# A selective scan's weighted states turned back by accumulating transposes, its output by channels in the same stage, and the norm of the second half carried into the next sublayer

## The diff under test

The weighted states are turned back to channels on the partitions as they are summed: four f32 transposes that accumulate in PSUM stand in the place of one product with the identity, and `ss_acc` holds one channel tile each, over 512 tokens. The gate input `zs` is made by channels too, and the skip term is one 512-column product per channel tile. The gates of the first half come together, after all its sums. The gated output then needs no transposes; the output product, the residual sum, the statistics and the norm of the first four tiles move into the scan's stage (`Finish`), the first four projections between the last transposes and sums. The next sublayer's stage takes the norm of the other four tiles at its head (`Carry`), and the stages `turned_out` and `layer_norm` go.

```diff
-def L1_attn(g, W):
+def L1_attn(g, W, weights):
     with ExitStack() as ctx:
         sb, pb = places(g, ctx)
-        xc, zs = sb("xc", [P, 4, TOK]), sb("zs", [P, NT, 512])
+        xc, zs = sb("xc", [P, 4, TOK]), sb("zs", [P, 4, TOK])
         delta, dx = sb("delta", [P, 4, TOK]), sb("dx", [P, 4, TOK])
         bct = sb("bct", [P, NT, 32])
         rows = RowsAhead(g, ctx)
         scan_inputs(g, W, xc, zs, delta, dx, bct, rows)
-        selective_scan(g, W, delta, dx, xc, rows, bct, zs)
-        turned_out(g, zs, W("wout", 4))
...
         ht = [pb(f"ss_ht{i}", [P, HT]) for i in range(2)]
         acc = [pb(f"ss_acc{i}", [P, HT]) for i in range(4)]
         with stage(g, "ss_aexp ss_aneg ss_zeroed ss_skips ss_decayed ss_input ss_state ss_turned ss_weighted "
-                      "ss_summed ss_gated") as (
-                block, aexp, aneg, zeroed, skips, decayed, input_ready, state, turned, weighted, summed, gated):
+                      "ss_summed ss_gated " + Finish.NAMES) as (
+                block, aexp, aneg, zeroed, skips, decayed, input_ready, state, turned, weighted, summed, gated, *sems):
+            fin = Finish(g, ctx, sems, [x[:].rearrange("p b t -> p (b t)") for x in decay], ht)
             order = [(hf, n, m) for hf in range(2) for n in range(NS) for m in range(CT)]
             @block.sync
...
                 for c in range(2, rows.chunks):
                     sp.wait_ge(input_ready, rows.NEACH * CT * (c - 1))
                     rows.read(c)
+                if weights_at is not None:
+                    sp.wait_ge(g.weights_in, weights_at)
             @block.gpsimd
             def _(pool):
...
                         decays(i + 1)
                     if i >= LAG + 1:
                         weights(i - LAG - 1)
+                fin.root(0)
+                fin.store(0)
             @block.tensor
             def _(pe):
...
                                                    g.ident)
                     last.then_inc(turned, 1)
-                def skip_of(hf, t):
-                    for m in range(CT):
-                        nc.tensor.matmul(acc[t][:, m * P:m * P + P], xc[:, m, hf * HT + t * P:hf * HT + t * P + P],
-                                         skip[:, m, :], start=(m == 0), stop=False)
+                def skip_of(hf, m):
+                    nc.tensor.matmul(acc[m][:, :], skip[:, m, :], xc[:, m, hf * HT:hf * HT + HT], start=True, stop=False)
                 def sums(k):
                     hf, n, t = order[k]
-                    if hf == 1 and n == 0:
-                        pe.wait_ge(gated, t + 1)
-                        skip_of(hf, t)
                     pe.wait_ge(weighted, k + 1)
-                    nc.tensor.matmul(acc[t][:, :], g.ident, hc[k % 3][:, :], start=False,
-                                     stop=(n == NS - 1)).then_inc(summed, 1)
+                    for m in range(CT):
+                        last = nc.tensor.matmul(acc[m][:, t * P:t * P + P], hc[k % 3][:, m * P:m * P + P], g.ident,
+                                                is_transpose=True, start=False, stop=(n == NS - 1 and t == CT - 1))
+                    last.then_inc(summed, 1)
+
+                def project(t):
+                    fin.multiply(t, lambda k: zs[:, k, t * P:t * P + P], wout)
                 pe.wait_ge(skips, CT)
-                for t in range(CT):
-                    skip_of(0, t)
+                for m in range(CT):
+                    skip_of(0, m)
                 for i in range(U + LAG + 2):
                     if LAG <= i < U + LAG:
                         turns(i - LAG)
+                    if i == U // 2 + LAG + 2:
+                        for m in range(CT):
+                            pe.wait_ge(gated, m + 1)
+                            skip_of(1, m)
                     if i >= LAG + 2:
                         sums(i - LAG - 2)
+                    if i == U + 1:
+                        project(0)
+                        project(1)
+                    if i == U + 3:
+                        project(2)
+                    if i == U + 4:
+                        project(3)
+                for m in range(CT):
+                    pe.wait_ge(gated, CT + m + 1)
+                for t in range(4, NT):
+                    project(t)
+                fin.turn(0)
             @block.vector
             def _(dve):
-                def gate(hf, t):
-                    dve.wait_ge(summed, U // 2 * hf + U // 2 - CT + t + 1)
-                    y = zs[:, 4 * hf + t, :]
-                    nc.vector.tensor_tensor(y, acc[t][:, :], y, ALU.mult).then_inc(gated, 1)
+                def gate(hf, m):
+                    dve.wait_ge(summed, U // 2 * hf + U // 2)
+                    y = zs[:, m, hf * HT:hf * HT + HT]
+                    nc.vector.tensor_tensor(y, acc[m][:, :], y, ALU.mult).then_inc(gated, 1)
                 for x in decay:
                     nc.vector.memset(x[:], 0.0).then_inc(zeroed, 1)
...
                     nc.vector.tensor_tensor_scan(h[group % 2][:, m, :], decay[i % 2][:].rearrange("p b t -> p (b t)"),
                                                  u_in[i % 3][:, :], 0.0, ALU.mult, ALU.add).then_inc(state, 1)
-                    if hf == 1 and n == 1:
-                        gate(0, m)
-                for t in range(CT):
-                    gate(1, t)
-                dve.wait_ge(gated, 2 * CT)
+                    if i == U // 2 + LAG + 1:
+                        for c in range(CT):
+                            gate(0, c)
+                for t in range(3):
+                    fin.add(t)
+                    if t >= 1:
+                        fin.observe(t - 1)
+                for m in range(CT):
+                    gate(1, m)
+                fin.add(3)
+                fin.observe(2)
+                fin.observe(3)
+                fin.variance(0)
+                for t in range(4, NT):
+                    fin.add(t)
+                    if t == 5:
+                        fin.normalise(0)
+                    if t >= 5:
+                        fin.observe(t - 1)
+                fin.observe(NT - 1)
...
         quarters = [(b, c, t) for b in range(B) for c in range(2) for t in range(2)]
         with stage(g, "bc_projected bc_copied bc_squared bc_reduced bc_mean bc_root bc_inverse bc_ones bc_zeroed bc_v_ready "
                       "bc_v_stored bc_kchain bc_qchain bc_kmade bc_qmade bc_landed_00 bc_landed_01 bc_landed_10 bc_landed_11 "
-                      "bc_scored bc_exp bc_used bc_out_stored bc_out_turned bc_recip bc_normed " + Finish.NAMES) as (
+                      "bc_scored bc_exp bc_used bc_out_stored bc_out_turned bc_recip bc_normed " + Carry.NAMES + " " +
+                      Finish.NAMES) as (
                 block, projected, copied, squared, reduced, mean, root, inverse, ones_made, zeroed, v_ready,
                 v_stored, kchain, qchain, kmade, qmade, landed_00, landed_01, landed_10, landed_11,
                 scored, exped, used, out_stored, out_turned, recip, normed, *sems):
-            fin = Finish(g, ctx, sems, [], [sc[0], sc[1]])
+            carry = Carry(g, sems[0:6], [po[0][:, :], po[1][:, :]])
+            fin = Finish(g, ctx, sems[6:], [], [sc[0], sc[1]])
             landed = ((landed_00, landed_01), (landed_10, landed_11))
             def item(n):
...
             def _(pe):
                 for n in range(2 * NT):
                     project(n)
+                    if n in (3, 4, 5, 6):
+                        carry.turn(n - 3)
+                    if n == 8:
+                        pe.wait_ge(carry.stored, 4)
                 project_values(0)
                 project_values(1)
                 for i in range(G + 2):
...
                     act.wait_ge(mean, k)
                     nc.scalar.activation(rs[:, part, :], rs[:, part, :], ACT.Sqrt).then_inc(root, 1)
+                carry.root()
                 for n in range(2 * NT):
                     take(n)
+                    if n in (3, 4, 5, 6):
+                        carry.store(n - 3)
                     if n == 4:
                         root_of(slice(0, 4), 1)
                 root_of(slice(4, 2 * NT), 2)
...
                         for t in range(2 * b, 2 * b + 2):
                             fin.observe(t)
-                for i in range(2):
-                    nc.vector.memset(po[i][:, :], 0.0).then_inc(zeroed, 1)
+                carry.variance()
+                carry.normalise()
                 for n in range(2 * NT):
                     reduce(n)
                     if n == 3:
...
                 query_terms(2)
                 invert(slice(4, 8), 2)
                 query_terms(3)
+                dve.wait_ge(carry.stored, 4)
+                for i in range(2):
+                    nc.vector.memset(po[i][:, :], 0.0).then_inc(zeroed, 1)
                 for i in range(G + 3):
                     if 2 <= i < G + 2:
                         store_out(i - 2)
...
-def turned_out(g, y, w):
```

(15 more changed lines are left out.)

## The computation

```python
x_conv = silu(causal_conv(x))                    # x, z = split(in_proj(h)); 512 channels each
delta = softplus(dt_low @ dt_proj.T + bias)      # dt_low, Bm, Cm from x_conv
deltaA = exp(delta[b, d] * A[d, n])              # n = 0 .. 15
dBu = delta * Bm * x_conv
def step(h, inp):                                # over the tokens
    dA, dbu, c = inp
    h = dA * h + dbu                             # h[b, d, n]
    y = einsum('bdn,bn->bd', h, c)
    return h, y
y = ys + x_conv * D
y = y * silu(z)
out = y @ out_proj.T                             # 512 -> 256
x = layernorm(x + out)
```

## Baseline

| | before |
|---|---|
| measured, median of three | 1829.82 us (1827.53 to 1831.83) |
| span of the profiled execution | 1821.2 us |
| PE (TensorE matmul) busy | 1540.5 us, 85% |
| DVE (VectorE) busy | 1303.3 us, 72% |
| ACT (ScalarE) busy | 1040.6 us, 57% |
| POOL (GpSimd) busy | 583.5 us, 32% |
| scan `ss_h`, 128 x | DVE 146.4 us, mean 1203 ns |
| input `ss_u`, 128 x | POOL 158.9 us, mean 1275 ns |
| decay and weighting, 128 x each | ACT 87.9 and 86.8 us |
| transposes `ss_ht`, 512 x | PE 76.7 us |
| sums `ss_acc`, 256 records for 128 products | PE 130.7 us |

### Profiler output for the unedited kernel

How to read it: one execution, slowest core, us unless ns; L and a number is a source line. 1 busy time by engine, 2 the same in 40 slices (tenths; PEclk the granted TensorE clock), 3 DMA queues, 4 the chain that set the end, 5 groups by cost and what they waited for, 6 DMA issues and landing times. The chain is left out here.

```text
span 1821.2 us, 26193 instructions
## 1 busy us (share of the span) xinstructions
PE 1540.5 (85%) x8949; PEld 915.7 (50%) x8949; DVE 1303.3 (72%) x2658; ACT 1040.6 (57%) x2073; POOL 583.5 (32%) x511
## 2 busy tenths in 40 slices
PE   7957899999999899899988988875899979646945
PEld 3643466666677653556563256662222235324623
DVE  3776867667676544888848659747999967684788
ACT  2123555556564424898847848635899933526835
POOL 0205443141310000898816220003993000234540
PEclk9989999999999999999999979997555579867969
DMA  5000000000000010111005431008999930001000
GB/s 228 27 5 29 1 1 1 1 1 1 1 1 1 1 66 24 36 47 49 33 24 106 77 87 33 28 10 226 155 185 185 183 65 1 7 21 73 2 1 24
DMA packets 213682, 93.02 MB, mean 51 GB/s; under 512 B 205968, under 2 KB 206992, under 8 KB 211888
## 3 DMA queue, kind: packets, MB, share of 16 engines
q1 hardware_dynamic: 213408, 90.97, 22.0%
q10 hardware_dynamic: 144, 0.40, 0.1%
HBM read 39.36 MB, written 1.11 MB: 22 GB/s over the span
## 5 line engine op out<-in xcount | busy, mean ns | idle before, releaser
L1087 POOL TENSOR_TENSOR ss_u<-dx,b_rows 128x512 f32<-128x512 f32 x128 | 158.9, 1275 | 227.2 <-POOLq L195 215.8
L786 ACT ACTIVATE gq_p<-gq_s,gq_bias,gq_rq 128x512 f32<-128x512 f32 x128 | 98.4, 773 | 119.2 <-DVE gq_bias L856 119.1
L2186 ACT ACTIVATE qc_p<-qc_s,qc_bias,sq 128x1024 int16<-128x1024 f32 x128 | 154.0, 1203 | 17.3 <-DVE qc_bias L2152 7.0
L719 POOL TENSOR_TENSOR gq_xw<-gq_x,weights 128x512 f32<-128x512 f32 x48 | 67.9, 1414 | 291.7 <-ACT gq_x L746 291.0
L1173 DVE TENSOR_TENSOR_SCAN ss_h<-ss_decay,ss_u 128x512 f32<-128x512 f32 x128 | 146.4, 1203 | 19.6 <-PE ss_ht L1127 16.2
L2150 DVE TENSOR_REDUCE qc_mx<-qc_s 128x1 f32<-128x1024 f32 x128 | 155.4, 1214 | 3.0 <-PE qc_s L2085 3.0
L2085 PE MATMUL qc_s<-kT,qT 64*128 64x512 bf16 x256 | 130.8, 618 | 12.5 <-ACT qc_p L2186 7.1
L1142 PE MATMUL ss_acc<-ss_hc,consts 128*128 128x512 f32 x256 | 130.7, 594 | 0.0
L654 PE MATMUL gq_s<-gq_KT,gq_QT 128*128 128x512 f32 x256 | 121.8, 599 | 3.7 <-ACT gq_p L786 3.7
L676 PE MATMUL gq_o<-gq_pT,gq_V 128*128 128x256 f32 x512 | 121.2, 379 | 1.4 <-DVE gq_pT L890 1.4
L853 DVE TENSOR_REDUCE gq_mx<-gq_s 128x1 f32<-128x512 f32 x128 | 88.1, 691 | 43.9 <-PE gq_s L654 43.4
(11 more groups left out here) (628 smaller groups left out, 3697.6 us busy)
## 6 DMA issues: line engine op xcount, KB each, us to landing
b_rows<-b_rows SPq DMA_DIRECT2D x16, 512.0 KB, 3.7
weights<-in_weights SPq DMA_DIRECT2D x1, 6152.0 KB, 17.1
weights<-in_weights SPq DMA_DIRECT2D x1, 5248.0 KB, 17.1
weights<-in_weights SPq DMA_DIRECT2D x1, 3072.0 KB, 10.1
weights<-in_weights SPq DMA_DIRECT2D x2, 1155.0 KB, 5.1
weights<-in_weights SPq DMA_DIRECT2D x1, 2156.0 KB, 7.5
qc_pT<-qc_p SPq DMA_TRANSPOSE x128, 3.3
weights<-in_weights SPq DMA_DIRECT2D x1, 1410.0 KB, 9.0
```

What stands on the lines that cost most here:

```text
L786: nc.scalar.activation(pr[c % 2][:, t, :], sc[t][:, :], ACT.Exp, bias=bias[:, c, t:t + 1], scale=rq[b % 2][:, t, u:u + 1], accum_out=sm[:, ...
L1087: nc.gpsimd.tensor_tensor(u_in[i % 3][:, :], dx[:, m, hf * HT:hf * HT + HT], rows.rows[c % 2][:, n % rows.NEACH, :], ALU.mult).then_inc(in ...
L2186: nc.scalar.activation(pi[i % R][:, :], sc[i % 3][:, :], ACT.Exp, bias=bias[:, i:i + 1], scale=sq[:, t, h:h + 1], accum_out=sm[:, i:i + 1] ...
```

## Measured

The edit saved 1.2% of the run time.

The changed kernel takes 1805.72 us (median of four runs, 1802.72 to 1811.86) against 1828.73 us for the one before: ratio 0.9878, 95% interval 0.9856 to 0.9899, so 18 to 26 us faster. The forecast was 1812 us, 1804 to 1820.

What follows compares the result with a forecast made beforehand. The prediction took TensorE to bound the scan loop at 1.30 us a unit, with GpSimd next at 1.24. Loop 6 us plus end 13 less carried norm 1.5 gave 17.5 us saved: 1812 us, range 1804 to 1820.

Steps and rivals of the forecast that it cites:

- TensorE as the limit before: Scan loop before the change: TensorE sets the pace at 1.30 us a unit; the vector engine waits 0.62 us per four scans.
- GpSimd as the next limit: Scan loop after the change: TensorE needs 0.88 us a unit, so GpSimd follows as limit at 1.24 us.
- The step that missed: Between the scan loop's halves: four gates and four skip products in one burst cost 1.5 us, leaving 6 us net.
- the loop's 7.5 us: Scan loop: a pace faster by 0.06 us a unit over 128 units saves 7.5 us, before the burst's cost.
- The end: From the last scan's end to the next sublayer's first product: 25 us instead of 37.6, 13 less.
- three terms: After the last scan: transposes, sums, first-half projections 10.7 us; second-half projections 7.3; gates 3 plus add, transposes, stores, stage change 3.7.
- the carried norm: At the next stage: costs about 1.5 us on ScalarE and the vector engine.
- The forecast's slower case: Scan loop with TensorE staying at half speed: units of 1.76 us add 59 us, ending near 1875 us; slower given 0.03.
- the forecast's 17.5 us: Whole kernel: total gain of 17.5 us, from 6 in the loop plus 13 at the end less 1.5 for the carried norm.

## Review

### Why the prediction was right in its direction, and which term was off

- **The main cause.** The kernel is 20 to 23 us faster because the weighted states are summed by accumulating transposes. They cost TensorE 0.44 us a unit (a tile of 128 tokens for all four channel tiles) in place of 0.86, take it off the path in the scan loop, and leave the output by channels, so that no second transposition is needed. The loop gives 9.1 us and the end 12.6, less 1.3 in the next stage. With only the transposing flag taken off the sums, the same four products leave the same layout but cost 0.89 us, and the kernel was 15.1 us slower (1824.0 against 1808.9 us). Of the end, most is the one stage that the layout allows: with the output product and the norm back in stages of their own the kernel was 8.1 us slower (1817.0 us). The two prices overlap at the end and don't add up to the gain.
- **TensorE as the limit before: right.** The scans waited 16.2 us for its transposes before, 0.7 us after, and 21.7 us with the sums as plain products.
- **GpSimd as the next limit: right.** TensorE gave up 0.42 us a unit, some 54 us over 128 units, and the loop got 9.1 us shorter (172.3 to 163.2), because GpSimd needs 158.1 / 128 = 1.235 us for each input. With inputs of 384 in place of 512 columns the loop fell by another 5.1 us and then stood at ScalarE's 1.18 us a unit. Where the rest of TensorE's time went is thus shown: into waiting for the engines next in line.
- **The step that missed.** The forecast said that the four gates and four skip products between the halves "now come in one burst, which I price at 1.5 us", taken off the loop's 7.5 us to leave 6. The sign was wrong. The kernel before already paid about 3.5 us at this crossing, since its skip products ran on TensorE, which set the pace; after, GpSimd, the new limit, loses 1.29 + 0.55 = 1.8 us. With the sums as plain products TensorE set the pace again, and the same burst cost 4.0 us. So the crossing saved about 1.7 us rather than costing 1.5, and the loop gave 9.1 us rather than 6. The pace itself gave about 7, close to the 7.5 forecast.
- **The end: right in sum, by luck, with three terms off.** It took 25.1 us, as counted. The last transposes, sums and first-half projections took 11.6 us (10.7 counted, with the sums of four units where six were left) and the second-half projections 8.85 us (7.3 counted), the first of them 3.4 us at a granted clock of 0.60 and then 0.50; gates, transposes and stage change took less (4.6 against 6.7). The next stage, which takes the carried norm, got 1.3 us longer (1.5 counted; 0.6 to 1.5 in the four executions that have it).
- **The clock: not where it was feared.** The forecast's slower case was a loop at half clock. In the loop's later part TensorE was granted 1.00, the 2.4 GHz level, over 55 us in which it did nothing but transposes (365 recorded, of states and of sums). The level counts for transposes: eight of the norm's, at the end of the next stage, took 1.04 us at a granted 1.00 in the changed kernel and 1.92 us at 0.50 in the one before. The Trainium skill, "TensorE: Matmul & The Clock Gate", Part 4 (PE-mode transpose), states that the full clock does not engage for transposes. The trace differs for these f32 transposes, and the measurement decides. The clock did fall behind the loop: the four gates of the second half come together, TensorE idles 2.8 us, and the next 3.4 us ran at 0.60 and 0.50, some 1.6 us lost (3.4 against 1.8 us for one tile's projection).
- The Trainium skill, "Perfetto Trace Analysis", section Transposes, advises the transpose mode over a standard product, as it skips the arithmetic. The trace agrees: 0.44 against 0.89 us for four f32 tiles of 128 x 128, one record each against two.
- **The measured difference** was 23.0 us at first and 19.8 us when the changed kernel was measured again. Loop, end and next stage together give 20.3 and 20.1 us in two executions. That the forecast's 17.5 us was short comes from the crossing above; what the first measurement has beyond 20 us isn't settled, and lies within its interval.

### What to carry to other kernels

A sum over tiles that are transposed anyway can be done by the transposes themselves, accumulating in PSUM: here, in f32, that halved TensorE's time for it and left the layout that the next product wants. Before counting a gain, put the engines' times for one unit beside each other: when the limit stood at 1.30 us and the next ones at 1.235 and 1.18, freeing 0.42 us was worth 0.06. A cost that is moved is to be priced against what it cost before on the engine that set the pace then, and not against nothing.

### What was not expected of the hardware

The clock fell to its 1.2 GHz level after one idle time of 2.8 us in the changed kernel, and stayed full after one of 1.7 us at the like place in the kernel before (granted 1.00 from 914 to 923); with the end in stages of its own an idle time of 3.4 us had the same drop to 0.50. Gates that come one by one, each after its own sum, had kept TensorE's pause short. The idle time alone doesn't settle it: near the end of the next stage TensorE sat idle for 3.00 us in both kernels, behind the same products at 1.00, and the transposes that followed were granted 1.00 in the changed kernel and 0.50 in the one before.

A record's length is not the engine's time per instruction here. With the shorter inputs ScalarE's decay records had a mean of 787 ns, with the full ones 712, though one decay followed another at 1.18 us, faster than the 1.24 with full ones (896.78 to 898.02). Its records overlapped more, by 0.23 us against 0.06; steps from start to start tell the pace.
